# A vision tower with routed experts: first loads in parts, bias rows sent early, the routed rows' turn and the early table moved, sums begun between the last sends

### Which function is being tuned?

```python
# x: 64 images of 3x96x96, 36 patches of 16x16 and a class token each: 37 tokens of 192
h = patches(x) @ W.T + b                       # 768 -> 192
h = concat([cls_tok, h])
n = layernorm(h)
q, k, v = (einsum(n, W_) + b_ for Q, K, V)     # 12 heads of 64
h = h + einsum(softmax(causal(q k / 8)) v, W_O) + b_O
n = layernorm(h)                               # 2368 tokens
top2 of softmax(n @ gate_w + gate_b), of 8 experts, renormalised
h = h + sum over top2 of p * (gelu(n @ w1[e] + b1[e]) @ w2[e] + b2[e])   # 192 -> 768 -> 192
```

### What was edited?

Six things are done. The token weights and the first block of images are loaded in two parts each, and the first product waits for the first parts alone. The bias of Q, K and V is split and sent through DRAM early, into rows of the tiles' not yet written residuals, and copied in three pieces; the lower half of the weights is loaded after the fifth block of images. The weights' low parts are worked out in 12 halves instead of six whole pieces, in another order. On TensorE the transposes of the routed rows come after the sixth projection of a turn, and the gate's product after the values' product; VectorE's routing comes after the splitting of expert weights. The early table is worked out in three parts, one after turn 6 and two in turn 7. GpSimd begins the sums of the first 12 expert tiles before the last routed rows are sent; the sends stand between them.

```diff
-                sp.dma_start(wtok[:, :, :], tok_wt[:, :, :]).then_inc(ld_tokw, 16)
-                load_x(0)
+                sp.dma_start(wtok[:, 0:KH0, :], tok_wt[:, 0:KH0, :]).then_inc(head_in, 16)
+                sp.dma_start(xin[0][:, 0:KH0, :], xt[0, :, 0:KH0, :]).then_inc(head_in, 16)
+                sp.dma_start(wtok[:, KH0:KF, :], tok_wt[:, KH0:KF, :]).then_inc(ld_tokw, 16)
+                sp.dma_start(xin[0][:, KH0:KF, :], xt[0, :, KH0:KF, :]).then_inc(x_in[0], 16)
                 sp.dma_start(rowb, row_bias[:, :]).then_inc(ld_rowb, 16)
                 sp.dma_start(ident[:, :], ident_in[:, :]).then_inc(ld_ident, 16)
+                sp.dma_start(braw, b_qkv.rearrange("(p k) -> p k", p=96)).then_inc(ld_bqkv, 16)
                 load_x(1)
-                sp.dma_start(braw, b_qkv.rearrange("(p k) -> p k", p=96)).then_inc(ld_bqkv, 16)
                 load_x(2)
                 sp.dma_start(wtop, w_qkv[0:P, :]).then_inc(ld_wtop, 16)
                 load_x(3)
-                for r in range(2):
-                    sp.dma_start(wlow[r * D1:(r + 1) * D1, :], w_qkv[P:D, :]).then_inc(ld_wlow, 16)
-                sp.dma_start(bo[:, :], bo_rows[:, :]).then_inc(ld_bo, 16)
                 for n in range(NX, NIT):
                     sp.wait_ge(emb_done, 2 * (n - NX) + 2)
                     load_x(n)
-                    if n == NX + 1:
+                    if n == NX:
+                        for r in range(2):
+                            sp.dma_start(wlow[r * D1:(r + 1) * D1, :], w_qkv[P:D, :]).then_inc(ld_wlow, 16)
                         sp.wait_ge(bhl_done, 1)
                         for m in range(2):
                             sp.dma_start(bqkv_split[m, :].rearrange("(p k) -> p k", p=96), bhl[:, m, :]).then_inc(bhl_w, 16)
-                    if n == NIT - 2:
-
-                        sp.wait_ge(whi_done, 6)
-                        sp.wait_ge(wlo_done, 6)
+                    if n == NX + 1:
+
                         sp.wait_ge(bhl_w, 32)
-                        sp.dma_start(wlow[D1:D1 + 2, :], bqkv_split[:, :]).then_inc(bhl_in, 16)
+                        sp.dma_start(brow, bqkv_split[:, :]).then_inc(bhl_in, 16)
+                        sp.dma_start(bo[:, :], bo_rows[:, :]).then_inc(ld_bo, 16)
...
+                def add_rows(u, scaled):
+                    pool.wait_ge(y_scaled, scaled)
+                    pool.sem_inc(settled, 1)
+                    nc.gpsimd.indirect_dma_start(
+                        out=acc[:, :], out_offset=bass.IndirectOffsetOnAxis(idx[u][:, :], 0),
+                        in_=yout[u][:, :], in_offset=None, bounds_check=NTOK + P - 1, oob_is_err=True,
+                        compute_op=ALU.add).then_inc(sent[u], 16)
+
+                def rows_added(i, u):
+
+                    pool.wait_ge(sent[u], i * 16 + 16)
+                    pool.sem_inc(added, 1)
+
                 for i in range(LASTP):
                     rstd_b(2 * i + 1)
                     gate_exp(i)
                     rstd_b(2 * i + 2)
-                    if i == LASTP - 1:
-                        rstd_b(2 * i + 3)
-                        send_rows(i, 0, 3)
-                        gate_exp(i + 1)
-                        send_rows(i, 3, 4)
-                    else:
+                    if i < LASTP - 1:
                         send_rows(i)
-                send_rows(LASTP)
-
+
+                send_rows(LASTP - 1, 0, 1)
+
+                for j in range(2):
+                    pool.wait_ge(acc_w[j], 16 * EARLYP)
+                add_rows(0, 3)
+                rstd_b(NT - 1)
+                for c in range(1, 4):
+                    send_rows(LASTP - 1, c, c + 1)
+                gate_exp(LASTP)
+                for t in range(1, NEARLY):
+                    rows_added((t - 1) // U, (t - 1) % U)
+                    add_rows(t % U, t + 3)
+                    if t <= 4:
+                        send_rows(LASTP, t - 1, t)
+                rows_added((NEARLY - 1) // U, (NEARLY - 1) % U)
                 for j in range(2):
                     pool.wait_ge(acc_w[j], 16 * NIT)
                 pool.wait_ge(w_acc0, 16)
-                with pool.Fori(0, NLOOP) as i:
+                with pool.Fori(NEARLY // U, NLOOP) as i:
...
-                    if s == 16:
-                        act.wait_ge(bhl_in, 16)
-                        nc.scalar.copy(wpq[D1:D1 + 2, WL1, :], wlow[D1:D1 + 2, 0:2 * HD])
-                        nc.scalar.copy(wpv[D1:D1 + 2, WL1, :], wlow[D1:D1 + 2, 2 * HD:3 * HD]).then_inc(wbias, 1)
+                    if 9 <= s < 12:
+                        bias_rows(s - 9)
...
-                    if 6 <= s < 12:
+                    if 6 <= s < 18:
                         weights_low(s - 6)
...
                         norm_probs(t1, lambda: o_norm(t0 - 1))
-                        route(i - 1)
                     else:
                         norm_probs(t1)
                     if 2 <= i <= 9:
                         low_b(i - 2)
+                    if i >= 1:
+                        route(i - 1)
+                    if i == EARLYP + 1:
+                        early_places()
...
                     if i == EARLYP:
+                        early_counts()
+                    if i == EARLYP + 1:
                         early_tables()
...
+                        if t == 0 and k == KH0:
+                            pe.wait_ge(ld_tokw, 16)
+                            pe.wait_ge(x_in[0], 16)
...
                     for c in range(2, 5):
                         qk_proj(i + 1, c)
+                    qk_proj(i + 1, 5)
                     if i >= 1:
                         x2_job(i - 1)
-                    qk_proj(i + 1, 5)
+                    pv_job(t0)
                     if i >= 1:
                         gate_job(i - 1)
-                    pv_job(t0)
```

More of the change, by code:

```diff
@@ L91, in vit_tower_kernel @@
         res = [resid[0:TT, t * D:(t + 1) * D] for t in range(NT)]
+        BT = NT - 3 * HD // D
+        brow = resid[D1:D1 + 2, BT * D:NT * D]
+        assert 3 * HD == (NT - BT) * D and HD % D == 0
         w1a = w1as[:, 0:EF].rearrange("p (e f) -> p e f", e=E)
@@ L100, in vit_tower_kernel @@
         w1bs = sb("w1bs", [P, 2 * EF])
-        NX = 4
+        NX, KH0 = 4, 2
         XE = KF * W2T
@@ L244, in vit_tower_kernel @@
             whi_done, wlo_done, wbias = semb("whi_done"), semb("wlo_done"), semb("wbias")
-            x_in = [semb(f"x_in{n}") for n in range(NX)]
+            head_in, x_in = semb("head_in"), [semb(f"x_in{n}") for n in range(NX)]
             mva_done, rsa_done, mvb_done, rsb_done = semb("mva_done"), semb("rsa_done"), semb("mvb_done"), semb("rsb_done")
@@ L277, in vit_tower_kernel @@
             LASTP = NIT - 1
+            WORDER = (0, 1, 3, 4, 2, 5)
             def real_rows(t):
@@ L336, in _ @@
                 sp.wait_ge(h_done, NT)
-                sp.wait_ge(wbias, 1)
+                sp.wait_ge(wbias, 3)
+                sp.wait_ge(wlo_done, 12)
                 sp.wait_ge(const_dve, 1)
@@ L476, in _, with weights_high @@
                 pool.wait_ge(w_acc0, 16)
-                with pool.Fori(0, NLOOP) as i:
+                with pool.Fori(NEARLY // U, NLOOP) as i:
                     for u in range(U):
[L479 to L487, removed]
+                        add_rows(u, i * U + (u + 3))
+                        rows_added(i, u)
             @block.scalar
             def _(act):
-                def weights_high(m):
+                def weights_high(n):
+                    m = WORDER[n]
                     cols = slice(m % 3 * HD, (m % 3 + 1) * HD)
@@ L498, in weights_high, with bias_rows @@
                         nc.scalar.copy(wp(WHH, 0, P, cols.start, cols.stop), wlow[:, cols]).then_inc(whi_done, 1)
+                def bias_rows(m):
+                    act.wait_ge(bhl_in, 16)
+                    nc.scalar.copy(wp(WL1, D1, D1 + 2, m * HD, (m + 1) * HD), brow[:, m * HD:(m + 1) * HD]).then_inc(wbias, 1)
                 def tokens_high(t):
@@ L596, in _ @@
                     pt_evac(t0, 2)
-                    for c in range(2, 5):
+                    for c in range(2, 6):
                         qk_evac(i + 1, c)
@@ L600, in _ @@
                         x2_evac(i - 1)
-                    qk_evac(i + 1, 5)
                     if i == LASTP - 1:
@@ L685, in embed_out @@
                     dve.wait_ge(emb_done, t + 1)
+                    if t >= BT and (t - BT) % (HD // D) == 0:
+                        dve.wait_ge(wbias, (t - BT) // (HD // D) + 1)
                     nc.vector.tensor_tensor(res[t], bank[4 + j][0:TT, 0:D], rowb, ALU.add).then_inc(h_done, 1)
@@ L707, in tokens_low, with weights_low @@
                                             ALU.subtract).then_inc(xt_low, 1)
-                def weights_low(m):
-                    dve.wait_ge(whi_done, m + 1)
-                    c0, c1 = m % 3 * HD, (m % 3 + 1) * HD
+                def weights_low(n):
+                    m = WORDER[n // 2]
```

(21 more changed lines are left out.)

### What does the profiler show before the change?

One profiled execution on the slowest core, in us unless ns is written; L12 is line 12 of the kernel. 1 busy time (PEld: TensorE's weight loads), 2 busy tenths in 40 slices (PEclk: granted clock), 3 DMA queues, 4 the chain that ended last, 5 costly groups with the idle time before them and its releaser, 6 DMA issues.

```text
span 601.3 us, 13122 instructions
## 1 busy us (share of the span) xinstructions
PE 544.2 (91%) x4345; PEld 517.3 (86%) x4346; DVE 374.4 (62%) x1099; ACT 246.7 (41%) x554; POOL 180.7 (30%) x207
## 2 busy tenths in 40 slices
PE   5898979999999999989999969879999999999960
PEld 5887868998999999988999959779999999999950
DVE  2794576776777767795767896654455455545510
ACT  1333335455554555533556643313333333333320
POOL 5332200014324042240324051643333333333332
PEclk9997989999999999996999999979999999999995
DMA  8942046001001010160002540243222332332211
GB/s 320 252 154 92 1 94 127 7 7 30 20 21 34 7 31 13 24 239 8 18 23 50 218 147 16 65 75 48 42 41 40 48 44 39 46 44 42 41 20 20
DMA packets 26509, 39.16 MB, mean 65 GB/s; under 512 B 7740, under 2 KB 23130, under 8 KB 25690
## 3 DMA queue, kind: packets, MB, share of 16 engines
q1 hardware_dynamic: 14206, 25.72, 14.9%
q0 software_dynamic: 11968, 8.09, 10.0%
q10 hardware_dynamic: 288, 4.72, 2.0%
HBM read 27.55 MB, written 10.88 MB: 64 GB/s over the span
## 4 chain that ended last, share of the span: by engine, by line
PE 59%; DVE 19%; POOL 6%; DMA 6%; issue 6%; ACT 2%; DVEq 0%; POOLq 0%; SPq 0%
PE bank L1208 13%; POOL queue L423 5%; PE bank L1048 5%; PE bank L1133 4%; PE bank L1024 4%; PE bank L1193 4%; PE bank L1064 4%; DMA wb<-in_xt 3%; DMA out<-yout,idx 3%; PE bank L1081 3%; PE bank L1118 3%; PE bank L1183 2%; DVE rinv L738 2%; DVE pr L741 2%; PE bank L1185 2%
## 5 line engine op out<-in xcount | busy, mean ns | idle before, releaser
L481 POOL DMA_INDIRECT out<-yout,idx x44 | 67.9, 1544 | 134.6 <-ACT yout L571 92.8
L1208 PE MATMUL bank<-w2s,hidt 128*128 x528 | 95.0, 330 | 1.9 <-ACT hidt L566 0.8
L1048 PE MATMUL bank<-xpar,wpq 128*128 128x222 f32 (+1 forms) x660 | 87.4, 285 | 6.5 <-ACT qk L510 3.6
L1208 PEld LDWEIGHTS bank<-w2s,hidt 128*128 128x128 f32 x528 | 88.7, 192 | 2.9 <-issue 2.8
L1048 PEld LDWEIGHTS bank<-xpar,wpq 128*128 128x128 f32 (+1 forms) x660 | 79.6, 196 | 8.3 <-ACT qk L510 4.0
L423 POOL DMA_INDIRECT queue<-xr,sli x44 | 63.0, 1432 | 60.6 <-issue 57.8
L893 DVE TENSOR_TENSOR ysum<-bank,b2s 128x192 f32<-128x192 f32 x44 | 15.7, 357 | 88.5 <-PE bank L1208 88.4
L561 ACT ACTIVATE hid<-bank 128x384 f32<-128x384 f32 x88 | 38.3, 488 | 63.4 <-PE bank L1187 63.4
L510 ACT COPY qk<-bank 128x444 f32<-128x444 f32 x66 | 34.8, 530 | 61.5 <-PE bank L1048 61.5
L1024 PE MATMUL bank<-wb 128*111 128x192 f32 x264 | 49.9, 343 | 8.8 <-DMA wb<-in_xt 8.8
L1024 PEld LDWEIGHTS bank<-wb 128*111 128x111 f32 x264 | 45.1, 187 | 8.9 <-issue 6.5
(11 more groups left out here) (187 smaller groups left out, 1058.8 us busy)
## 6 DMA issues: line engine op xcount, KB each, us to landing
wb<-in_xt SPq DMA_DIRECT2D x11, 666.0 KB, 7.2
xq<-queue SPq DMA_DIRECT2D x44, 97.0 KB, 1.9
w1bs<-in_w SPq DMA_DIRECT2D x2, 1536.0 KB, 14.2
w1as<-in_w SPq DMA_DIRECT2D x1, 3072.0 KB, 11.0
w2s<-in_w ACTq DMA_DIRECT2D x1, 2880.0 KB, 9.9
out<-h SPq DMA_DIRECT2D x21, 83.2 KB
w2s<-in_w ACTq DMA_DIRECT2D x1, 1728.0 KB, 7.0
wb<-in_w_qkv SPq DMA_DIRECT2D x1, 1152.0 KB, 10.0
```

The costliest lines, as they stand in the source:

```text
L481: nc.gpsimd.indirect_dma_start(out=acc[:, :], out_offset=bass.IndirectOffsetOnAxis(idx[u][:, :], 0), in_=yout[u][:, :], in_offset=None, bo ...
L1048: last = mm(bank[b][:, n * W2T:(n + 1) * W2T], wpq[0:rows, w, cols], xp[0:rows, i, x, :], start=(m == 0), stop=(m == len(STEPS) - 1))
L1208: last = mm(bank[y_bank(t)][:, 0:D], hidt[:, k, :], w2_f[:, bass.ds(e * (KH * D) + k * D, D)], start=(k == 0), stop=(k == KH - 1))
```

### How fast was the old version?

| stretch (us) | TensorE busy | VectorE busy | GpSimd busy | granted clock |
|---|---|---|---|---|
| 0 to 20 | 13.17 | 7.72 | 9.79 | 1.00 |
| 20 to 40 | 17.36 | 17.55 | 6.26 | 1.00 |
| 40 to 60 | 16.92 | 10.17 | 4.74 | 0.83 |
| 220 to 240 (a plain turn of the loop) | 20.00 | 15.31 | 4.34 | 1.00 |
| 260 to 280 (behind the early table) | 16.98 | 15.44 | 7.09 | 0.82 |
| 280 to 300 | 20.00 | 13.32 | 4.81 | 0.92 |
| 380 to 400 (last routing, first experts) | 15.51 | 14.42 | 10.85 | 0.90 |
| 540 to 560 (experts) | 20.00 | 9.66 | 6.16 | 1.00 |
| 580 to 602 | 1.36 | 0.36 | 6.01 | 0.58 |

### What happened to the run time?

The kernel now needs 4.5% less time.

The changed kernel took 575.17 us (median of four runs, 574.07 to 575.36) against 603.11 us for the kernel before in the runs beside it. The ratio is 0.9545, with a 95% interval of 0.9522 to 0.9569. The profiled span is 572.9 us instead of 601.3 us, 28.4 us less. TensorE is busy 94% of it.

A forecast was written before the change was run, and what follows sets the result against it. The prediction took TensorE as the bound, with gains where it waits and in the sums at the end: 8 + 4.5 + 6 + 11 = 29.5 us, less 2.5 us for new waits, giving 575 us, range 565 to 587.

The forecast's parts named there:

- new waits: Whole kernel: a deduction of 2.5 us from the summed gains of 29.5 us, for waits the change might add.
- the start: First embedding product: half-loads let it begin with half the bytes, about 2 us earlier; part of the 8 us.
- the final sums: End of the kernel: serial sums started after the first scaling keep pace with TensorE, gaining 11 us.
- the rest of the embedding: Embedding after the first loads: image order, early bias rows, halved subtractions and clock, within the 8 us in all.
- the loop: Attention loop: 4.5 us from the wait for routed rows plus 6 us from the early table in three parts.
- the forecast's 12 us: End: sums begin 12 us late, at 392.6 us, though the first scaled tile is ready at about 380.4.
- The wait for routed rows: Attention loop: 5.0 us of waits in eight turns; a 1.12 us projection placed ahead covers them, gaining 4.5 us.
- The early table: Two loop turns around it: costs 7.4 us; in three parts most fits VectorE's idle time, gaining 6 us.
- The bias rows: Embedding's end: the 2.9 us TensorE wait for them goes because they come early; part of the 8 us.
- The low parts in halves: Embedding: VectorE subtractions in halves spread work that stretched several steps from 2.15 to 2.6 us.
- The images ahead of the lower weights: Embedding: image loads ahead take most of the about 2 us wait, which the forecast placed before the ninth block.
- The way to a slower end that the forecast named: GpSimd's early sums hold up the last tiles' routing and bias copies stall ScalarE's embedding: 610 us; slower given 0.02.

### Why was the prediction right, and where its terms were not?

The forecast was 575 us, from four gains of 8, 4.5, 6 and 11 us less 2.5 us for new waits; 575.17 us was measured. That the two lie so close is luck: by the profiles the start came out 4.0 us worse than forecast and the final sums 2.7 us worse, the rest of the embedding 3.6 us better, the loop 2.6 us better and the new waits 1.9 us smaller.

**The main cause.** The time fell because TensorE lost most of its waits in the embedding and the loop, with the low clock behind them (20.1 us by the time of its last product), and because the final sums were begun early (8.3 us). The largest single part is the sums: with them put back behind the last sends the kernel took 583.2 us, 8 us more, although TensorE was done 3.4 us sooner than in the changed kernel. With the order of a turn put back it took 579.94 us, with the bias rows late 578.54 us, with the early table in one piece 578.65 us, which is 4 to 5 us more each by the ratios to the kernel before. No one part carries the change.

**The sums, forecast at 11 us.** The mechanism was right: they run strictly one after another, each waiting for the one before to land, and before the change they began about 20 us after the first scaled tile (371.8 us; the forecast's 12 us went by 379.9, the first one in a view that began at 380 us and so left out one of the 44). The size was too high by 2.7 us: with the sums started 1.4 us behind the first scaling, the end gave 8.3 us. The lag behind the last scaling fell from 11.4 to 3.2 us, not to nothing: the steps between the sixth sum, at 389.71 us, and the last, at 564.96, are 4.61 us on average, beside 4.59 us for a tile on TensorE. The two now have about the same pace, and the sums have no slack to catch up with. The kernel lets no two sums overlap. The Trainium skill, "DMA: Bandwidth & Descriptors", "Rules for kernel authors", says that another write to the same bytes that lands between an accumulating transfer's read and its write is lost, and that one should wait for the earlier transfer's semaphore; no run here let two of them overlap.

**The wait for routed rows, forecast at 4.5 us.** Right: a turn fell from 25.58 to 24.88 us, 0.70 us in each of eight turns, 5.6 us. With the transposes put back ahead of the sixth projection the turn was 25.6 us again. Behind the wait stood GpSimd: the statistics that VectorE needs for the rows were queued behind four sends of the turn, and the chain of waits ran through them from one turn's transposes to the next's. The projection placed ahead (1.12 us) covers the wait.

**The early table, forecast at 6 us of 7.4.** It gave all of the 7.4: the two turns around it fell from 58.63 to 49.86 us, within 0.1 us of two plain turns (49.76). So in three parts it costs nothing that shows, and with the 5.6 us of the routed rows the loop gave 13.1 us where 10.5 was forecast. Put in one piece into the new order the table cost 4.9 us in these turns, not 7.4. TensorE's stall was as long there (3.2 us, 3.0 before the change), but the low clock behind it was shorter: 0.71 and 0.89 over 9 us, where it was 0.60 and 0.84 over 17 us before. So putting the table back alone gives less than what it cost in the old kernel; why the clock came back sooner is open.

**The start, forecast at 2 us of gain for loads in parts.** This step failed, and in sign. "Half-loads let the first six-step product begin with half the bytes": they hold a third of them. It did begin at 3.96 us instead of 6.83, ran four matmuls, and stood still until 8.46 us for the rest, which landed at 8.3 us where the whole had landed at 6.7. TensorE's first rows, before and after (start us, us, what, idle time before it):

```profile
6.83 7.71 PE L1024 MATMUL bank<-wb 128*111 128x192 f32 x36 [6.83 <-DMA wb<-in_xt]
```

```profile
3.96 1.62 PE L1069 MATMUL bank<-wb 128*111 128x192 f32 x4 [3.96 <-DMA wb<-in_xt]
...
8.46 8.03 PE L1069 MATMUL bank<-wb 128*111 128x192 f32 x32 [2.87 <-DMA wb<-in_xt]
```

Then it started slowly a second time. Before the change TensorE made 3 to 4 matmuls a microsecond until about 10 us and 7 or 8 from there on; after it, 4 to 5 until 13.4 us:

```profile
8.80:9.80 1.00, 1.00 (x4) 0.97 (x4) 1.00 1.09 438
9.80:10.80 1.00, 1.00 (x7) 0.98 (x7) 1.00 0.96 398
10.80:11.80 1.00, 1.00 (x8) 1.00 (x8) 1.00 1.03 433
```

```profile
11.40:12.40 1.00, 1.00 (x4) 0.96 (x4) 1.00 0.99 412
12.40:13.40 1.00, 1.00 (x5) 0.97 (x4) 1.00 1.03 429
13.40:14.60 1.20, 1.20 (x8) 1.19 (x7) 1.00 0.99 405
```

These are TensorE's matmuls of the first products, the kernel before above and the changed one below (columns: us, busy time of PE, the matmuls, and PEld, their weight loads, clock, DMA share, GB/s). The fourth product was 2.0 us later than before the change in this run, and 0.9 to 2.0 us later over six runs that load in parts; with whole loads in the changed kernel it was 0.6 us later, in one run. So the parts cost 0.3 to 1.4 us instead of gaining 2, and the other 0.6 us is not traced: the order of the other first transfers had changed too. The granted clock stands at 1.00 all the while, and the DMA share is near 1.0 at either pace. The Trainium skill, "TensorE: Matmul & The Clock Gate", "What's actually happening", has it that "the default state is throttled, and activity releases the throttle"; the matmuls' pace, half at first, would fit that, but the clock column doesn't show it, so the cause of the slow pace stays open.

**The rest of the embedding.** Counted from the fourth product on, it gave 9.6 us where the forecast had about 6, and that paid for the start. The bias rows are 4.6 us of it: the wait was 2.9 us as read, and the clock that fell to 0.57 for 4 us behind it cost the rest. The low parts in halves are 2.1 us. The images ahead of the lower weights took away the 2.0 us wait before the ninth product (the fifth block, not the ninth as the forecast had it); it isn't in the waits after, and no run shows this part alone. About 0.9 us is not assigned.

**New waits, forecast at 2.5 us.** There were few: TensorE lost 0.6 us among the experts. The way to a slower end that the forecast named, sums that hold up the last routing, showed only in small: the last send started at 387.0 us, and at 370.7 us with the sums behind the sends, and from the first output projection behind the loop to its last product TensorE took 232.1 us against 229.9 us there (230.9 to 231.6 us in the other runs). A gap of 2.9 us ahead of the seventh expert tile stayed. Before the change the wait there was put down to VectorE's bias sum (3.1 us); after it, to the load of the tile's rows.

### What carries over to other kernels?

Where two strictly serial chains have nearly the same step, the one that begins later sets the end: look at when the second could start, not only at its step. A wait of TensorE costs more than its length where the clock falls behind it (2.9 us became 4.6), so a small wait early in a stage is worth removing. Starting on a part of the data did not pay here: the rest was not there when the part was used up, and TensorE stopped and started slowly twice.

### What did the runs show of the hardware that was not expected?

After the gap ahead of the seventh expert tile the granted clock fell to 0.50 in the changed kernel (376 to 380 us), and the step between two tiles' second products was 5.86 us there (379.85 to 385.71) instead of 4.59 (columns: us, busy time of PE, PEld, VectorE, ScalarE and GpSimd, clock, DMA share, GB/s):

```profile
376.00:380.00 4.00, 3.94 (x13) 3.51 (x12) 1.41 (x6) 0.01 (x1) 2.97 (x2) 0.50 0.51 103
380.00:384.00 4.00, 4.00 (x22) 3.98 (x21) 0.63 (x2) 1.10 (x3) 0.00 (x0) 0.70 0.06 8
```

In the run with the sums behind the sends the same gap was as long (2.7 us) and the clock stayed at 1.00:

```profile
374.00:382.00 8.00, 6.50 (x40) 6.20 (x41) 4.42 (x16) 2.30 (x6) 1.68 (x3) 1.00 0.47 77
```

From the fourth expert tile's second product to the sixth's, which takes in the gap and what follows it, TensorE took 15.7 us in the changed kernel, 16.1 us before the change, 13.0 us in the run with the sums behind the sends and 14.3 to 14.6 us in the five other runs with one part put back, with gaps of 2.6 to 3.3 us. What decides whether the clock falls there is not shown. So up to 3 us come and go at this place from run to run, and the start varies by 1.1 us over the six runs that load in parts. A part that is worth 2 us in its own stage can't be priced at the end from one profile.
